# Slot registers loaded partly ahead and partly in the slots, and a gate table loaded earlier, in a two-layer mixture-of-experts kernel

## What was changed

SyncE, ScalarE and TensorE load the registers of only the first 28 slots ahead of the slots, in two windows of 14. The other 14 are loaded one by one at the end of the engine's work for slots 4 to 17. TensorE's loads of `flag` and `beyond` move behind its slots. In the second expert stage ScalarE runs a SiLU of one column behind the exponential of the routing weights, ahead of its fill rows.

```diff
+    AHEAD, LATER = 28, 4
...
-        def all_slots(table, kind, largest):
-
-            half = MAIN // 2
-            return window(table, kind, 0, 0, half, largest) + window(table, kind, half, 0, MAIN - half, largest)
+        def first_slots(table, kind, largest):
+
+            half = AHEAD // 2
+            return [*window(table, kind, 0, 0, half, largest), *window(table, kind, half, 0, AHEAD - half, largest)]
+
+        def next_slot(held, table, kind, s, largest):
+
+            if LATER <= s < LATER + MAIN - AHEAD:
+                held.extend(window(table, kind, AHEAD + s - LATER, 0, 1, largest))
...
+                    next_slot(rows, slot_row, ENG.SP, s, E * RUN - P)
...
-                run_slots(step, 0, all_slots(slot_row, ENG.SP, E * RUN - P))
+                run_slots(step, 0, first_slots(slot_row, ENG.SP, E * RUN - P))
...
                 nc.scalar.activation(gap[:], gap[:], ACT.Exp).then_inc(gap_exp[l], 1)
+                if l == 1:
+                    nc.scalar.activation(adjT[:, 3, 0:1], gcn_b[:, 0:1], ACT.Silu)
                 load_runs(act, ENG.Activation, l, range(E // 2, E))
...
             def first_up_weights(l):
-                half = MAIN // 2
+                half = AHEAD // 2
                 held = window(slot_expert, ENG.Activation, 0, 0, half, E - 1)
                 for s in range(UP):
                     up_weights(l, 0, s, held[s])
-                return held + window(slot_expert, ENG.Activation, half, 0, MAIN - half, E - 1)
+                return [*held, *window(slot_expert, ENG.Activation, half, 0, AHEAD - half, E - 1)]
...
                     up_weights(0, *rounds(i, h, -UP), experts[s + UP])
+                next_slot(experts, slot_expert, ENG.Activation, s, E - 1)
...
                     up_weights(1, *rounds(i, h, -UP), experts[s + UP])
+                next_slot(experts, slot_expert, ENG.Activation, s, E - 1)
...
                         T.transpose(bank[h % 2][:, 0:P], slot_in[:, h, 0:D], ident[:]).then_inc(row_turned[l], 1)
+                    next_slot(experts, slot_expert, ENG.PE, s, E - 1)
...
                 pe.wait_ge(slots_known[l], 1)
                 pe.wait_ge(down_w_in[l], 16)
+                run_slots(step, DOWN, first_slots(slot_expert, ENG.PE, E - 1))
                 if l == 0:
                     held_flag.append(pe.value_load(flag[0:1, 0:1], min_val=0, max_val=N))
                 more.append(is_beyond(pe))
-                run_slots(step, DOWN, all_slots(slot_expert, ENG.PE, E - 1))
```

## The program it belongs to

```python
    x = x + _L0_gnn_ref(_layernorm(x, axis=-1), adj, L0_gnn_w)
    x = x + _L0_ffn_ref(_layernorm(x, axis=-1)[None], ...)[0]     # top-2 of 16, relu(x w1 + b1) w2 + b2
    x = x + _L1_gnn_ref(_layernorm(x, axis=-1), adj, adj, ...)
    x = x + _L1_ffn_ref(_layernorm(x, axis=-1)[None], ...)[0]     # top-2 of 16, (silu(x w1) * (x w2)) w3
```

## The kernel as it stood

| what | before |
|---|---|
| time, median of 3 | 416.39 us |
| time of the profiled execution | 415.74 us |
| its span in the trace | 414.0 us |
| TensorE busy | 310.2 us (75%) |
| VectorE busy | 271.9 us (66%) |
| GpSimd busy | 207.3 us (50%) |
| ScalarE busy | 187.0 us (45%) |
| HBM traffic | 132 GB/s over the span |

### One profiled run, no edit

One profiled execution on the slowest core, in us unless ns is written; L12 is line 12 of the kernel. 1 busy time (PEld: TensorE's weight loads), 2 busy tenths in 40 slices (PEclk: granted clock), 3 DMA queues, 4 the chain that ended last, 5 costly groups with the idle time before them and its releaser, 6 DMA issues. The chain is left out here.

```text
span 414.0 us, 7165 instructions
## 1 busy us (share of the span) xinstructions
PE 310.2 (75%) x1823; PEld 236.1 (57%) x1824; DVE 271.9 (66%) x1022; ACT 187.0 (45%) x420; POOL 207.3 (50%) x286
## 2 busy tenths in 40 slices
PE   3778999999942089898943998999941199999900
PEld 3665566547831088686741444446731199999800
DVE  4899884254787969788538897355887145555416
ACT  4789685452310049787752335524200044444400
POOL 3365164037747327777764331117767146766620
PEclk9989999999985569999985899999975599999955
DMA  8978562501103857675341039001168777887445
GB/s 277 424 310 329 203 212 73 141 0 47 52 26 93 123 145 199 192 199 166 89 142 66 0 109 299 0 0 39 54 172 197 157 238 259 265 269 260 151 147 162
DMA packets 50619, 65.05 MB, mean 157 GB/s; under 512 B 7348, under 2 KB 38497, under 8 KB 48528
## 3 DMA queue, kind: packets, MB, share of 16 engines
q1 hardware_dynamic: 31440, 38.51, 29.2%
q10 hardware_dynamic: 14400, 17.59, 14.0%
q0 software_dynamic: 4736, 8.47, 6.8%
HBM read 41.89 MB, written 12.94 MB: 132 GB/s over the span
## 5 line engine op out<-in xcount | busy, mean ns | idle before, releaser
L534 POOL DMA_INDIRECT expert_out<-slot_out,early x84 | 85.1, 1013 | 57.9 <-DVE early L1184 28.2
L1461 PE MATMUL bank<-adjT,xagg 128*128 128x512 f32 (+1 forms) x272 | 98.1, 501 | 0.6 <-ACT xagg L830 0.6
L520 POOL DMA_INDIRECT dispatched<-xmoe,pos x64 | 62.3, 974 | 30.7 <-issue 18.3
L1461 PEld LDWEIGHTS bank<-adjT,xagg 128*128 128x128 f32 x272 | 49.2, 192 | 27.0 <-issue 23.0
L1365 PEld LDWEIGHTS bank<-ident,region 128*128 128x128 f32 x256 | 33.6, 156 | 28.0 <-issue 24.1
L1365 PE MATMUL bank<-ident,region 128*128 128x128 f32 x256 | 37.6, 298 | 14.6 <-DMA region<-in_adj_dram 8.4
L1490 PE MATMUL bank<-slotT,adjT 128*128 128x128 f32 x336 | 45.7, 280 | 0.0
L1105 DVE SCALAR_TENSOR_TENSOR adjT<-adjT 128x512 f32<-128x512 f32 x64 | 42.0, 685 | 2.4 <-POOL shift L582 2.3
L715 ACT ACTIVATE adjT<-adjT 128x512 f32<-128x512 f32 x64 | 38.6, 626 | 8.1 <-DVE adjT L1105 7.4
L1490 PEld LDWEIGHTS bank<-slotT,adjT 128*128 128x128 f32 x336 | 42.1, 197 | 0.1
L948 DVE TENSOR_SCALAR_CACHE_REDUCE hbuf<-region 128x2048 bf16<-128x2048 f32 x16 | 36.5, 2279 | 8.0 <-DMA region<-in_adj_dram 7.3
(11 more groups left out here) (174 smaller groups left out, 508.9 us busy)
## 6 DMA issues: line engine op xcount, KB each, us to landing
region<-in_adj_dram SPq DMA_DIRECT2D x16, 1024.0 KB, 6.1
adjT<-region ACTq DMA_DIRECT2D x42, 256.0 KB
slot_in<-dispatched SPq DMA_DIRECT2D x84, 65.0 KB
region<-in_L_ffn_w_dram ACTq DMA_DIRECT2D x42, 128.0 KB
region<-in_L_ffn_w_dram SPq DMA_DIRECT2D x2, 2048.0 KB, 11.4
adjT<-expert_out SPq DMA_DIRECT2D x4, 512.0 KB, 5.5
region<-expert_out SPq DMA_DIRECT2D x3, 512.0 KB, 6.6
expert_out<-slot_out,early POOLq DMA_INDIRECT x84, 3.1
```

The costliest lines, as they stand in the source:

```text
L520: G.indirect_dma_start(out=dispatched, out_offset=bass.IndirectOffsetOnAxis(ap=pos[:, k, t:t + 1], axis=0), in_=xmoe[:, t, :], in_offset=N ...
L534: G.indirect_dma_start(out=expert_out, out_offset=bass.IndirectOffsetOnAxis(ap=early[:, s:s + 1], axis=0), in_=slot_out[:, h, :], in_offse ...
L1461: product = T.matmul(sum_bank(u), xagg[:, j, :], adjT[:, j, t0 * P:(t0 + n) * P], start=(j == 0), stop=last)
```

## On the chip

The edit cost 0.54% of the run time.

| what | before | after |
|---|---|---|
| median of 22 runs each, same chip | 416.31 us | 418.16 us |
| lowest and highest run | 414.23, 418.71 | 416.69, 422.37 |
| ratio, 95% interval | | 1.0054 [1.0033, 1.0074] |
| profiled execution | 415.74 us | 418.98 us |
| its span in the trace | 414.0 us | 417.2 us |

What follows compares the result with a forecast made beforehand. The prediction took SyncE's register loads and the scattered tokens to bound the first row, and TensorE, full at 1.45 us a slot, the second layer's slots. It summed -0.3 + 0.7 = +0.4 us to 416.8 us, range 414.6 to 420.0 us.

Steps and rivals of the forecast that it cites:

- the likeliest case: Whole kernel: time within 0.3% of before, chance 0.42.
- the cost of the single loads: Second expert layer's slots, TensorE: most of each load hidden, about 0.05 us a slot left, 0.7 us in all.
- The strongest way to slower: Slots: each load stalls TensorE by its whole 0.19 us, 2.7 us, 419.1 us; slower by over 0.3% had chance 0.35.
- The first row: Ahead of the second layer's first slot row: SyncE's shorter fill gains 0.0 to 0.5 us, -0.3 us in the sum.
- The gate table: Second layer, ScalarE: 1.28 us taken away, but the first activation still waits 0.48 us for TensorE; gain nothing.
- The fill rows that it was feared to delay: ScalarE's share of the fill rows starts later, which may eat part of SyncE's gain; no size given.
- The first expert stage: Fewer loads ahead bring nothing there; if its slots stretch too, as much again as the second layer's 2.7 us.

## Review

### Why the prediction was right or wrong

The prediction was 416.8 us, no change, with 414.6 to 420.0 us as its range. The time, 418.16 us, lies in the range, but the likeliest case failed: the kernel became slower by a ratio of 1.0054 [1.0033, 1.0074], which had been given a chance of 0.35.

**Main cause.** The register loads that SyncE and TensorE now make in the slots of the second expert stage. With these two engines' share alone the kernel had the whole loss (1.0068 [1.0040, 1.0096]); with all the registers ahead and the rest of the change in place it had none (0.9999 [0.9966, 1.0032]). In the traces the loss shows on TensorE: its 42 transpositions of that stage span 61.5 us on average in five kernels with loads in its slots and 59.9 us in six without, 1.6 us of the 2.2 us (0.0054 x 416.3). Of these 1.6 us the loads themselves are seen in about 0.6 us (an estimate from the traces), between the 9th and the 20th transposition; late rows take about 0.3 us there, 0.2 us lies behind, most of it late rows again, and 0.4 us lies in the first four slots, ahead of any single load on TensorE, where the granted clock rose later.

The loads' part arises where a slot row lands just in time. In most slots the load starts 1.2 to 1.3 us ahead of the transposition that it stands behind, under queued matmuls, and costs nothing. In the 9th to 26th slot, every slot with a load that took over 1.5 us either had its load start 0.5 us or less ahead or had the next row late. At the worst TensorE's queue has no lead over the array, and the load comes out in full. With a row landing 0.04 us ahead of its use, a slot took 2.37 us with a load behind it and 1.52 us without one, where 1.45 us is usual.

SyncE's loads were not run without TensorE's; but a slot's row is used 4.21 to 4.22 us behind its fetch's issue in the steady slots with SyncE's loads and without, so they do not put off the fetches there.

**The step that failed was the cost of the single loads, put at 0.7 us where the runs show about 2 us.** The prediction had said that TensorE, full at 1.45 us a slot, would hide most of each load and pay 0.05 us a slot, 0.7 us in all. Hiding is right as a mechanism: most slots kept 1.45 us with a load in them. But a load lasts 0.57 us on TensorE's queue, not the 0.19 us taken from the filled windows, and it is paid in lumps, in the few slots whose row comes late. The prediction asked only whether the queue holds enough matmuls, not what happens when the queue itself waits for a row. So the loss does not follow the count of loads: with 28 instead of 14 of them the span was 61.2 us against 61.1 us. The exposed loads by themselves, 0.6 us by the estimate above, come near the 0.7 us, but by luck, as they are no small cost in each slot. For rows that come late the sum had nothing.

**The strongest way to slower** had been named, the same engine standing still, at 0.19 us in each of 14 slots, 2.7 us. The loss of 2.2 us comes near that, but not by that way: few slots paid, and those 0.1 to 0.9 us each.

**The first row.** Of SyncE's shorter fill the prediction expected 0.0 to 0.5 us in the second stage, as the scatter follows closely, and nothing in the first. The gain was nothing in either: after the change, in the second stage, SyncE waited 3.0 us for the scattered rows and issued its first fetch 9.57 us behind the slot table instead of 8.13 us. So nothing is seen of this term, -0.3 us in the sum. That the scatter would follow closely was right: before the change SyncE's loads ended only 0.2 us ahead of the first fetch, with no wait between, but in two kernels with the same loads ahead (the gate table alone, and spare loads that were not in the program) SyncE still waited 1.1 and 1.0 us for the scatter, so there the loads bound nothing. Why the scatter landed later is open: over all traces the interval from the slot table to the first transposition overlaps with TensorE's loads in the slots and without, and holding two weight fetches back shortened it in one stage only.

**The gate table** was predicted to bring nothing, since the first activation waits for TensorE even behind its table load. Alone it measured 0.9994 [0.9966, 1.0022]. The fill rows that it was feared to delay left no later, 3.8 us ahead of the finished table with it and without.

**The first expert stage** was thought to stretch only in the worst case. It did not: from its slot table to the end of its last result write it took 73.79 us before and 73.25 us after, with the first row fetched 1.4 us later; over all traces it took 72.7 to 74.7 us with TensorE's loads in the slots and 73.0 to 76.9 us without. GpSimd's writes follow one another there at 1.29 us (median), and TensorE was busy for 26.2 of the 30 us from 160 to 190 us before the change. So TensorE has room there; that GpSimd sets the pace is a reading of these rows that no run tested.

What stays open is the rest. The traces, one for each kernel, show the loads themselves in a part of the loss only, and the runs set that loss at 0.3 to 0.7 per cent. From the 20th transposition on, three of the five kernels with loads need 32.2 to 32.7 us, the others 31.9 to 32.1 us, also behind the last load, and the kernel with TensorE's loads whose weight fetches were held back has its excess there and in the first slots alone. The latest row of slots 9 to 26 landed 4.16 to 5.10 us behind its issue with the loads and 3.4 to 4.1 us without; but behind the 26th slot rows took 4.19 and 4.31 us in two kernels without TensorE's loads, too. Whether the loads make rows later, or chance did, one trace for each kernel cannot tell, and whether the loads make the clock rise later cannot be told either.

### What to carry to other kernels

A register load ahead of a loop costs nothing while the loop's first data are still on their way; look first for what the engine would wait for next, before making the load shorter. A small load moved into the steady state of the engine that sets the pace is hidden only as long as that engine's queue has a lead; put it ahead of the loop, where it cost nothing that shows here, or on an engine with idle time (with ScalarE's loads alone in the slots the cost was not clear of zero). Ahead of the wait for data that may come late it may do as well, but no run here shows that. And count the instructions of an experiment: a spare load whose value nothing uses may not be in the program.

### What the runs showed of the hardware

A single register load took 0.28 us (median) on SyncE and 0.29 us on ScalarE; on TensorE's queue it took 0.30 us at the least and 0.57 us at the median, among matmuls. In a window SyncE's 21 registers took 2.18 us ahead of the second stage and the next 21 took 5.07 us, 0.10 and 0.24 us each, so the same load is twice as dear a few microseconds later. The Trainium skill, page "Runtime: NRT & Kernel Launch", section "Instruction fetch mechanics", gives about 200 ns a register, in bulk too; the loads that the page speaks of are from HBM. The loads here are from on-chip tables; the mean of both windows, 0.17 us (7.25 us by 42), is near that figure, and the single load here is dearer.

Row fetches that land 1.8 us behind their issue at best (median 2.2 us in the second stage before) took 3.2 us or more for one to three slots in a row, again and again: in the trace of before for slots 11 and 12 (3.64 and 3.90 us) and for slots 18 to 20 (3.74, 3.81 and 3.34 us), in that of after for slots 10 to 12 and 18 and 19. A row of the ring of four is used 4.22 us behind its issue in the steady slots, and in the trace of before no slot from the 4th on took longer than 1.45 us.

The last scatter's packets ended 2.5 and 2.7 us behind the end of its issue in the two stages before, and 4.6 and 4.3 us after the change (packet ends against the end of the GpSimd instruction). The kernel with the dropped spare loads, whose program does what the kernel before does, had 4.9 and 3.7 us: this interval varies by two microseconds from trace to trace, as much as the effect that was looked for.
